# A two-layer recurrent kernel: the second layer 12 steps behind instead of 8, its input products in blocks of eight steps

## The chip, the core and the metric

One Trainium2 chip, of which the kernel uses one core. The metric is the device time of one execution in microseconds (us). TensorE does matrix products, DVE (VectorE) sums and recurrences, ACT (ScalarE) sigmoid and tanh, POOL (GpSimd) the preparation of the inputs, SP (SyncE) issues the transfers.

## The reference

Inputs are x (8 sequences, 512 steps, 256 features), a state of 8 x 256 from which both layers start, and the weights. Each layer's output is added to its input.

```python
def step(carry, xw_t):                 # layer 0, xw_t = x_t @ Wx + b
    prev_h, prev_c = carry
    a = xw_t + prev_h @ Wh
    i = sigmoid(a[:, :H]); f = sigmoid(a[:, H:2*H]); o = sigmoid(a[:, 2*H:3*H]); g = tanh(a[:, 3*H:])
    next_c = f * prev_c + i * g
    next_h = o * tanh(next_c)

def step(h, x_t):                      # layer 1, x_t = x_t + (layer 0's output)
    fused = sigmoid(concat([x_t, h]) @ w_W + w_b)
    hidden_state, output_state = split(fused, 2)
    memory_state = x_t @ wx_W + wx_b + hidden_state * (h @ wh_W + wh_b)
    h_new = output_state * h + (1.0 - output_state) * tanh(memory_state)
```

## The kernel before

The features lie on the partitions: 256 features are two halves (K = 2) of 128, and a step of the 8 sequences is 16 columns. So that float16 products reach float32 accuracy, every weight and every input is split into a high and a low float16 part; each gate half therefore takes four weight tiles (two halves of features, high and low), and the two parts of the moving side lie side by side as columns.

Everything is written out by hand, without loops on the chip: each engine has a function slot(t), called for t = 0 to 519 (lines 650, 310, 444). Slot t holds step t of the first layer and step u = t - LAG of the second, with LAG = 8. tt = t % 8 is the place in a chunk of CH = 8 steps, c = t // 8 the chunk's number.

TensorE's order in a slot (lines 550 to 648), the recurrent part: the i gate with h0's high part (8 matmuls, after the semaphore h0_high); f (8) and g (8) after h0_ready; i with h0's low part (8); o (8) after z_f_ready, since f and o share a bank; then for the second layer, after h1_ready, hid (8), out (8) and cand (8, into b_mem). That is 64 matmuls of 8 to 32 columns.

Between them stand the products that need no recurrent state. They go into PSUM ahead of the steps, and the recurrent matmuls add to them. They are, for a chunk: four biases (one matmul of 256 columns each: `biases_i_hid`, `biases_g_out`, `biases_f_o`, `biases_mem`), which also clear the bank; 40 of `first_inputs`, numbered 0 to 39 (16 for i with 64 columns, then eight each for f, g, o, four a half, with 128 columns); and the second layer's `second_inputs`, 24 for each piece of HC = 4 steps (8 each for mem, hid, out), 64 columns each, so 48 for a chunk. A table of numbers (lines 577 to 648) says which of them stand ahead of hid and which behind cand in each of the eight slots.

There are four kinds of banks, two of each, used by turns (par = c % 2): b_i_hid, b_g_out, b_f_o, b_mem. Both layers use the banks of the same par in a slot. Where a second-layer product is written into a bank that DVE is reading, TensorE first waits (z_hid_ready, z_g_ready, z_out_ready).

DVE's order in a slot (lines 391 to 442): z_f (sum of the parts, line 324), the second layer's new state h1 (scan, line 369), z_g, h1's high part (line 375), f * cell (line 405), h1's low part (line 379, releases h1_ready), z_o, the cell scan (line 412), z_hid, h0's high part (line 419, releases h0_high), h0 itself (line 426), z_out, h0's low part (line 432, releases h0_ready), the memory scan (line 436), and line 440. ACT has the eight sigmoids and tanhs in slot order. POOL prepares pieces of four steps: it adds h0 to x (line 248), splits the sum into the ring x1_parts (line 219), splits x six pieces ahead, and adds h1 to the output piece (line 262), each after a given step's z_out (`calm`). SP stores four pieces at a time.

In slots 1 to 8 ACT and DVE also split the second layer's weights, one piece a slot.

Of the kernel before, what the change touches and what calls it, by code (L numbers as in the profile page):

```python
# [5 lines left out]
def recurrent_layers(nc, x, state0, wx0, wh0, wx1, wh1, biases, out):  # L6
# [8 lines left out]
    B = 8  # L15
# [8 lines left out]
    LAG = CH  # L24
# [10 lines left out]
    with ctx:  # L35
# [26 lines left out]
        XRING = 8  # L62
        x_parts = sb("x_parts", [P, XRING, HC, K, PART, B], F16)
        x1_parts = sb("x1_parts", [P, 2, HC, K, B, PART], F16)
# [24 lines left out]
        def bank(name):  # L89
            return ctx.enter_context(nc.psum_tensor(name, [P, 512], F32))  # L90

# [97 lines left out]
        def _(pool):  # L189
# [46 lines left out]
            AHEAD = 6  # L236
# [4 lines left out]
            for c in range(CHUNKS + 2):  # L241
# [3 lines left out]
                if c < CHUNKS:  # L245
# [5 lines left out]
                    high(c, x1_scaled, x1_part, c % 2, x1_up, x1_hi, x1_split)  # L251
                    calm(t + 1)
                    pool.wait_ge(x1_hi, c + 1)
                    low(x1_scaled, x1_part, c % 2, x1_split)
# [3 lines left out]
                if c >= 2:  # L258
                    pool.wait_ge(h1_whole, (c - 1) * HC)
                    calm(t + 3)  # L260
                    first = ((c - 2) * HC + LAG) % RING
                    pool.tensor_tensor(chunk(c - 2).rearrange("p (t s) -> p t s", t=HC), h1_all[:, first:first + HC, :, 1],  # L262
                                       chunk(c - 2).rearrange("p (t s) -> p t s", t=HC), ALU.add).then_inc(out_ready, 1)
# [50 lines left out]
        def _(dve):  # L314
# [67 lines left out]
            def slot(t):  # L382
# [3 lines left out]
                par = c % 2  # L386
                l0, l1 = t < STEPS, 0 <= u
# [39 lines left out]
                if l1:  # L427
                    dve.wait_ge(out_summed, u + 1)
                    add_parts(z_out, s_out[par][:, tt], z_out_ready)
# [4 lines left out]
                if l1:  # L434
                    dve.wait_ge(mem_terms, 2 * u + 2)
                    V.tensor_tensor_scan(out=mem[:, :], data0=hid_fours[:, :], data1=terms_of(par, tt),  # L436
# [12 lines left out]
        def _(pe):  # L449
# [25 lines left out]
            def first_inputs(c, lo, hi, parts=range(PART)):  # L475
# [5 lines left out]
                if lo == (0 if c == 0 else 2 * PER):  # L481
                    pe.wait_ge(x_split, (c + 1) * CH // HC)
# [13 lines left out]
            def second_inputs(piece, lo, hi):  # L496
                if not 0 <= piece < CHUNKS:
                    return
                u = piece * HC
                par, tt = (u + LAG) // CH % 2, u % CH  # L500
                if lo == 0:
                    if piece == 0:
                        pe.wait_ge(lo_ready["wx1"], 2 * K)
                    pe.wait_ge(x1_split, piece + 1)
# [35 lines left out]
            for biases_into in (biases_i_hid, biases_f_o, biases_g_out, biases_mem):  # L540
# [9 lines left out]
            def slot(t):  # L550
                u = t - LAG
                c, tt = t // CH, t % CH
                par, other = c % 2, (c + 1) % 2
                l0, l1 = t < STEPS, 0 <= u


                late, early = 2 * c - 1, 2 * c
# [5 lines left out]
                if tt == 7:  # L563
                    second_inputs(early, 14, 16)
                if l0:
# [7 lines left out]

# [3 lines left out]
                if c < FULL:  # L577
# [7 lines left out]
                if tt == 0:  # L585
                    first_inputs(c + 1, 16, 18)
                if tt == 1:
                    if t >= STEPS:
                        pe.wait_ge(mem_ready, u)
                    second_inputs(late, 0, 8)  # L590
                    first_inputs(c + 1, 18, 20)
                if tt == 2:
                    first_inputs(c + 1, 20, 22)
                if tt == 3:
                    first_inputs(c + 1, 22, 23)
# [92 lines left out]
```

## Time and profile before

| what | value |
|---|---|
| three runs | 1199.40, 1200.91, 1203.73 us; median 1200.91 |
| profiled execution | 1196.26 us, span 1194.5 us |
| TensorE matmuls | 1165.7 us busy (98% of the span), 38660 of them |
| TensorE weight loads | 1137.8 us (95%) |
| DVE | 1002.4 us (84%), 7723 instructions |
| ACT | 770.8 us (65%) |
| POOL | 320.5 us (27%) |

The span runs from the first to the last record of the profiled execution; the execution's own time lies 1.8 us above it. A matmul's row gives start and modelled length; the matmuls overlap, so the rate at which they go by is read from the start of one group to the start of the next, and the busy share of TensorE says little about whether it is at its limit. Idle times below about 0.15 us don't show in the rows.

### The profile page before, as it was taken

The page shows a single profiled execution, that of the slowest core. Times are in us where ns is not written, and L with a number is a line of the kernel's source. Part 1 is how long each engine was busy: PE and PEld are TensorE (multiplying, and loading weights), DVE is VectorE, ACT ScalarE, POOL GpSimd, SP SyncE. Part 2 cuts the span into 40 slices and gives each one's busy share as a digit, 9 for nine tenths or more (in the row PEclk, how much of TensorE's full clock was granted, in tenths as well). Part 3 has the DMA queues.
Part 4 walks back from the last instruction along what each step waited for, and adds up shares of the span by engine and source line. Part 5 has one row for each costly group of instructions (what it writes and reads, how often), then busy time and mean ns, then how long its engine had stood idle before and what let it go on. Part 6 is the DMA issues. An engine that isn't in the chain of part 4 may idle for free.

```text
span 1194.5 us, 91398 instructions
## 1 busy us (share of the span) xinstructions
PE 1165.7 (98%) x38660; PEld 1137.8 (95%) x38660; DVE 1002.4 (84%) x7723; ACT 770.8 (65%) x4109; POOL 320.5 (27%) x1037
## 2 busy tenths in 40 slices
PE   6999999999999999999999999999999999999995
PEld 5999999999999999999999999999999999999995
DVE  7888888888888888888888888888888888888885
ACT  4666666666666666666666666666666666666663
POOL 4222232232222222222222222222222222222210
PEclk8899999999999999999999999999999999999996
DMA  6000000000000000000000000000000000000000
GB/s 266 4 10 9 10 5 9 10 9 9 10 5 9 9 10 9 5 9 9 10 9 9 5 9 10 9 10 5 10 9 9 10 9 5 10 9 9 10 10 7
DMA packets 6089, 17.93 MB, mean 15 GB/s; under 512 B 784, under 2 KB 4912, under 8 KB 5296
## 3 DMA queue, kind: packets, MB, share of 16 engines
q1 hardware_dynamic: 5472, 12.06, 2.7%
q8 instruction: 304, 4.98, 1.7%
q14 instruction: 105, 0.86, 0.2%
q10 hardware_dynamic: 208, 0.02, 0.0%
HBM read 7.89 MB, written 4.19 MB: 10 GB/s over the span
## 4 chain that ended last, share of the span: by engine, by line
PE 97%; DVE 1%; issue 1%; ACT 0%; DMA 0%; ACTq 0%; POOLq 0%; DVEq 0%
PE b_i_hid L451 32%; PE b_f_o L451 27%; PE b_g_out L451 23%; PE b_mem L451 14%; DMA bias<-biases 0%; DVE mem L436 0%; DVE h_all L369 0%; ACT mix_pairs L308 0%; DVE h_parts L375 0%; DVE h_parts L379 0%; DVE h_parts L419 0%; DVE z_o L324 0%; ACT o_gate L298 0%; ACT t_cell L300 0%; DVE z_f L324 0%
## 5 line engine op out<-in xcount | busy, mean ns | idle before, releaser
L451 PE MATMUL b_i_hid<-h_parts,wh_parts 128*128 128x16 f16 (+2 forms) x12288 | 543.3, 172 | 12.4 <-DVE h_parts L379 9.0
L451 PEld LDWEIGHTS b_i_hid<-h_parts,wh_parts 128*128 128x128 f16 x12288 | 419.8, 96 | 26.8 <-DVE h_parts L379 10.9
L451 PE MATMUL b_f_o<-h_parts,wh_parts 128*128 128x32 f16 (+1 forms) x8192 | 375.4, 177 | 1.4 <-issue 0.7
L451 PE MATMUL b_g_out<-h_parts,wh_parts 128*128 128x32 f16 (+1 forms) x8192 | 360.6, 176 | 0.4
L451 PEld LDWEIGHTS b_g_out<-h_parts,wh_parts 128*128 128x128 f16 x8192 | 278.1, 96 | 1.1 <-issue 0.8
L451 PEld LDWEIGHTS b_f_o<-h_parts,wh_parts 128*128 128x128 f16 x8192 | 274.0, 96 | 4.9 <-issue 2.2
L451 PE MATMUL b_mem<-h_parts,wh_parts 128*128 128x32 f16 (+1 forms) x4096 | 201.5, 191 | 1.6 <-issue 1.3
L324 DVE TENSOR_REDUCE z_hid<-b_i_hid 128x16 f32<-128x32 f32 x512 | 97.9, 191 | 123.3 <-PE b_i_hid L451 123.3
L303 ACT ACTIVATE hid_fours<-z_hid 128x16 f32<-128x16 f32 x512 | 118.7, 232 | 117.4 <-DVE z_hid L324 117.0
L291 ACT ACTIVATE f_gate<-z_f 128x16 f32<-128x16 f32 x512 | 110.6, 216 | 119.5 <-DVE z_f L324 119.0
L298 ACT ACTIVATE o_gate<-z_o 128x16 f32<-128x16 f32 x512 | 110.5, 216 | 103.1 <-DVE z_o L324 101.2
L219 POOL TENSOR_TENSOR x_parts<-x_scaled,x_parts 128x64 f16<-128x64 f32 x256 | 81.4, 318 | 300.3 <-DVE z_out L324 299.7
L451 PE MATMUL b_i_hid<-x_parts,wx_parts 128*128 128x64 f16 x2048 | 157.4, 194 | 0.5 <-issue 0.5
L308 ACT ACTIVATE mix_pairs<-mem 128x16 f32<-128x16 f32 x512 | 118.2, 231 | 55.4 <-DVE mem L436 6.6
L451 PEld LDWEIGHTS b_mem<-h_parts,wh_parts 128*128 128x128 f16 x4096 | 150.9, 98 | 2.6 <-issue 2.1
L436 DVE TENSOR_TENSOR_SCAN mem<-hid_fours,b_mem 128x64 f32<-128x64 f32 x512 | 146.6, 286 | 3.9 <-PE b_mem L451 3.3
L451 PE MATMUL b_f_o<-x_parts,wx_parts 128*128 128x128 f16 x1024 | 144.3, 224 | 0.1
L324 DVE TENSOR_REDUCE z_f<-b_f_o 128x16 f32<-128x32 f32 x512 | 97.7, 191 | 50.7 <-PE b_f_o L451 7.6
L306 ACT ACTIVATE keep_pairs<-z_out 128x16 f32<-128x16 f32 x512 | 111.5, 218 | 18.2 <-DVE z_out L324 0.3
L451 PE MATMUL b_g_out<-x_parts,wx_parts 128*128 128x64 f16 (+1 forms) x1536 | 122.2, 202 | 0.0
L262 POOL TENSOR_TENSOR xs<-h_all,xs 128x64 f32<-128x64 f32 x128 | 41.1, 321 | 277.9 <-DVE z_out L324 274.9
L369 DVE TENSOR_TENSOR_SCAN h_all<-keep_pairs,mix_pairs 128x32 f32<-128x32 f32 x512 | 110.1, 215 | 2.0 <-ACT mix_pairs L308 1.9
(56 smaller groups left out, 2024.1 us busy)
## 6 DMA issues: line engine op xcount, KB each, us to landing
out<-xs SPq DMA_DIRECT2D x32, 128.0 KB, 2.0
xs<-x SPq DMA_DIRECT2D x1, 3840.0 KB, 19.8
stage<-wx SPq DMA_DIRECT2D x1, 1024.0 KB, 5.3
stage<-wh SPq DMA_DIRECT2D x1, 1024.0 KB, 7.2
stage<-wx SPq DMA_DIRECT2D x1, 768.0 KB, 8.6
stage<-wh SPq DMA_DIRECT2D x1, 768.0 KB, 10.0
xs<-x SPq DMA_DIRECT2D x1, 256.0 KB, 3.0
bias<-biases ACTq DMA_DIRECT2D x2, 8.0 KB, 4.7
```

What stands on the lines that cost most here:

```text
L219: pool.tensor_tensor(part(par, 1), batches(scaled), part(par, 0), ALU.subtract).then_inc(done, 1)
L262: pool.tensor_tensor(chunk(c - 2).rearrange("p (t s) -> p t s", t=HC), h1_all[:, first:first + HC, :, 1], chunk(c - 2).rearrange("p (t s) ...
L291: act.activation(f_gate[:, :], z_f[:, :], ACT.Sigmoid, scale=1 / ACC).then_inc(f_ready, 1)
L298: act.activation(o_gate[:, :], z_o[:, :], ACT.Sigmoid, scale=1 / ACC)
L303: act.activation(fourth(hid_fours, 2), z_hid[:, :], ACT.Sigmoid, scale=1 / ACC).then_inc(mem_terms, 1)
L306: act.activation(odd(keep_pairs), z_out[:, :], ACT.Sigmoid, scale=-1 / ACC).then_inc(keep_ready, 1)
L308: act.activation(even(mix_pairs), fourth(mem, 3), ACT.Tanh, scale=-1 / ACC).then_inc(mix_terms, 1)
L324: V.tensor_reduce(halves(z[:, :]), sums.rearrange("p m q b -> p m b q"), AX.X, ALU.add).then_inc(done, 1)
L369: V.tensor_tensor_scan(out=h1_all[:, (u + LAG) % RING].rearrange("p s two -> p (s two)"), data0=keep_pairs[:, :], data1=mix_pairs[:, :], i ...
L436: V.tensor_tensor_scan(out=mem[:, :], data0=hid_fours[:, :], data1=terms_of(par, tt), initial=0.0, op0=ALU.mult, op1=ALU.add).then_inc(mem ...
L451: return nc.tensor.matmul(o, w, rhs, start=start, stop=True, skip_group_check=True)
```

## The change

LAG becomes CH + HC = 12, so there are 524 slots. Since 12 is not a multiple of 8, the second layer has its own place and bank: uu = u % 8 and par1 = (u // 8) % 2. In slots tt = 0 to 3 the two layers use banks of the same par, in tt = 4 to 7 opposite ones. `second_inputs` takes a whole chunk, 24 matmuls of 128 columns, with x1_parts a ring of four pieces instead of two; they all stand in slots tt = 1 to 3, and the first layer's input products in tt = 4 to 7 and 0. The biases of mem move from tt = 3 to tt = 0, those of f and o from tt = 0 to tt = 4. The waits on z_hid, z_g and z_out ahead of the second layer's products are gone, and hid waits for i_ready only where both layers have the same par. POOL's output addition runs three pieces behind instead of two.

```diff
-    LAG = CH
+    LAG = CH + HC
...
-        x1_parts = sb("x1_parts", [P, 2, HC, K, B, PART], F16)
+        x1_parts = sb("x1_parts", [P, X1RING, HC, K, B, PART], F16)
...
-            for c in range(CHUNKS + 2):
+            for c in range(CHUNKS + LATE):
...
-                    add_parts(z_hid, s_hid[par][:, tt], z_hid_ready)
+                    add_parts(z_hid, s_hid[par1][:, uu], z_hid_ready)
...
-            def second_inputs(piece, lo, hi):
-                if not 0 <= piece < CHUNKS:
+            def second_inputs(c, lo, hi):
+                if not 0 <= c < FULL:
                     return
...
-                    o, values = sums[par][:, tt:tt + HC, j], x1_parts[:, piece % 2, :, k]
+                    o, values = sums[par][:, :, j], inputs[:, :, k]
...
-            for biases_into in (biases_i_hid, biases_f_o, biases_g_out, biases_mem):
+            for biases_into in (biases_i_hid, biases_f_o, biases_g_out):
...
+                if c <= FULL:
                     if tt == 0:
+                        if not l0:
+                            pe.wait_ge(h0_high, t)
                         biases_i_hid(other)
-                        biases_f_o(other)
+                        biases_mem(other)
+                    if tt == 1:
+                        second_inputs(c - 1, 0, 5)
                     if tt == 2:
                         biases_g_out(other)
+                        second_inputs(c - 1, 8, 12)
                     if tt == 3:
-                        biases_mem(other)
...
+                        second_inputs(c - 1, 15, 21)
+                if c + 1 < FULL:
+                    if tt == 4:
+                        biases_f_o(other)
+                        first_inputs(c + 1, 24, 28)
+                    if tt == 5:
+                        first_inputs(c + 1, 28, 32)
+                        first_inputs(c + 1, 5, 9)
+                    if tt == 6:
+                        first_inputs(c + 1, 9, 16)
+                        first_inputs(c + 1, 16, 18)
+                    if tt == 7:
+                        first_inputs(c + 1, 35, 40)
...
-                    if l0:
+                    if l0 and par1 == par:
                         pe.wait_ge(i_ready, t + 1)
...
+                if c <= FULL:
+                    if tt == 1:
+                        second_inputs(c - 1, 5, 8)
+                    if tt == 2:
+                        second_inputs(c - 1, 12, 15)
+                    if tt == 3:
+                        second_inputs(c - 1, 21, 24)
+                if c + 1 < FULL:
+                    if tt == 0:
+                        first_inputs(c + 1, 0, 5)
+                    if tt == 4:
+                        first_inputs(c + 1, 18, 21)
+                    if tt == 5:
+                        first_inputs(c + 1, 21, 24)
+                    if tt == 6:
+                        first_inputs(c + 1, 32, 35)
```

What this does to TensorE's order. The first place is the slot tt = 3 in the middle of the program, from the o gate's matmuls to the last before the next slot, as it stood before (names: bank<-moving side, weights; "waits" names the semaphore of the first matmul of a group).

```order
L451 MATMUL b_f_o<-h_parts,wh_parts 128x2x2x8 [waits z_f_ready]
L451 MATMUL b_f_o<-h_parts,wh_parts 128x2x2x8 x7
L451 MATMUL b_mem<-chosen,bias_rows 128x256
L451 MATMUL b_f_o<-x_parts,wx_parts 128x8x2x8
L451 MATMUL b_g_out<-x_parts,wx_parts 128x4x2x8 [waits z_g_ready]
L451 MATMUL b_g_out<-x_parts,wx_parts 128x4x2x8 x3
L451 MATMUL b_i_hid<-h_parts,wh_parts 128x2x2x8 [waits i_ready,h1_ready]
L451 MATMUL b_i_hid<-h_parts,wh_parts 128x2x2x8 x7
L451 MATMUL b_g_out<-h_parts,wh_parts 128x2x2x8 x8
L451 MATMUL b_mem<-h_parts,wh_parts 128x2x2x8 x8
L451 MATMUL b_i_hid<-x_parts,wx_parts 128x4x2x8 [waits z_hid_ready]
L451 MATMUL b_i_hid<-x_parts,wx_parts 128x4x2x8
```

The same slot tt = 3 after the change:

```order
L455 MATMUL b_f_o<-h_parts,wh_parts 128x2x2x8 [waits z_f_ready]
L455 MATMUL b_f_o<-h_parts,wh_parts 128x2x2x8 x7
L455 MATMUL b_i_hid<-x_parts,wx_parts 128x8x2x8
L455 MATMUL b_g_out<-x_parts,wx_parts 128x8x2x8 x5
L455 MATMUL b_i_hid<-h_parts,wh_parts 128x2x2x8 [waits i_ready,h1_ready]
L455 MATMUL b_i_hid<-h_parts,wh_parts 128x2x2x8 x7
L455 MATMUL b_g_out<-h_parts,wh_parts 128x2x2x8 x8
L455 MATMUL b_mem<-h_parts,wh_parts 128x2x2x8 x8
L455 MATMUL b_g_out<-x_parts,wx_parts 128x8x2x8 x3
```

The mem bias and the four-step products (128x4x2x8, 64 columns) have given way to nine eight-step products (128x8x2x8, 128 columns), six ahead of hid and three behind cand, without waits of their own.

The second place is the slot tt = 0 of TensorE after the change, from the o gate on:

```order
L455 MATMUL b_f_o<-h_parts,wh_parts 128x2x8 [waits z_f_ready]
L455 MATMUL b_f_o<-h_parts,wh_parts 128x2x8 x7
L455 MATMUL b_i_hid<-chosen,bias_rows 128x256
L455 MATMUL b_mem<-chosen,bias_rows 128x256
L455 MATMUL b_i_hid<-h_parts,wh_parts 128x2x2x8 [waits i_ready,h1_ready]
L455 MATMUL b_i_hid<-h_parts,wh_parts 128x2x2x8 x7
L455 MATMUL b_g_out<-h_parts,wh_parts 128x2x2x8 x8
L455 MATMUL b_mem<-h_parts,wh_parts 128x2x2x8 x8
L455 MATMUL b_i_hid<-x_parts,wx_parts 128x8x8 [waits x_split]
L455 MATMUL b_i_hid<-x_parts,wx_parts 128x8x8 x4
```

Here the mem bias now stands, in place of the f and o bias and two input products of f.

## Rows read from the trace of the kernel before

**Rows 1.** The page, parts 1 (busy time and share) and 4 (chain that ended last).

```profile
PE 1165.7 (98%) x38660; PEld 1137.8 (95%) x38660; DVE 1002.4 (84%) x7723; ACT 770.8 (65%) x4109; POOL 320.5 (27%) x1037
...
PE 97%; DVE 1%; issue 1%; ACT 0%; DMA 0%; ACTq 0%; POOLq 0%; DVEq 0%
```

**Rows 2.** Timeline, slot tt = 2: start us, length us, engine, line, operation, count.

```profile
415.93 0.37 PE L451 MATMUL b_f_o<-h_parts,wh_parts 128*128 128x32 f16 x8
...
416.33 0.19 DVE L324 TENSOR_REDUCE z_f<-b_f_o 128x16 f32<-128x32 f32 x1
...
416.80 0.27 PE L451 MATMUL b_g_out<-chosen,bias_rows 128*128 128x256 f16 x1
...
416.90 0.17 DVE L379 SCALAR_TENSOR_TENSOR h_parts<-h_all,h_parts 128x16 f16<-128x16 f32 x1
416.91 0.27 PE L451 MATMUL b_f_o<-x_parts,wx_parts 128*128 128x128 f16 x2
...
417.13 0.36 PE L451 MATMUL b_i_hid<-h_parts,wh_parts 128*128 128x32 f16 x8
...
417.53 0.19 DVE L324 TENSOR_REDUCE z_hid<-b_i_hid 128x16 f32<-128x32 f32 x1 [0.23 <-PE b_i_hid L451]
...
417.78 0.29 PE L451 MATMUL b_i_hid<-x_parts,wx_parts 128*128 128x64 f16 x4
...
417.93 0.18 DVE L432 SCALAR_TENSOR_TENSOR h_parts<-h_all,h_parts 128x16 f16<-128x16 f32 x1
...
418.16 0.36 PE L451 MATMUL b_f_o<-h_parts,wh_parts 128*128 128x32 f16 x8
```

**Rows 3.** Timeline, the slot tt = 3 behind it.

```profile
418.56 0.19 DVE L324 TENSOR_REDUCE z_f<-b_f_o 128x16 f32<-128x32 f32 x1
...
419.02 0.38 PE L451 MATMUL b_mem<-chosen,bias_rows 128*128 128x256 f16 x1
...
419.19 0.26 PE L451 MATMUL b_f_o<-x_parts,wx_parts 128*128 128x128 f16 x1
...
419.80 0.19 DVE L324 TENSOR_REDUCE z_hid<-b_i_hid 128x16 f32<-128x32 f32 x1 [0.27 <-PE b_i_hid L451]
```

**Rows 4.** Timeline of TensorE, tt = 2 one chunk later.

```profile
433.85 0.36 PE L451 MATMUL b_f_o<-h_parts,wh_parts 128*128 128x32 f16 x8
```

**Rows 5.** Timeline of TensorE, tt = 1 in the last chunk of the first layer.

```profile
1165.87 0.37 PE L451 MATMUL b_f_o<-h_parts,wh_parts 128*128 128x32 f16 x8
...
1167.07 0.36 PE L451 MATMUL b_i_hid<-h_parts,wh_parts 128*128 128x32 f16 x8 [0.18 <-DVE h_parts L379]
...
1168.10 0.37 PE L451 MATMUL b_f_o<-h_parts,wh_parts 128*128 128x32 f16 x8
```

**Rows 6.** Timeline of TensorE, filler in tt = 1 and in tt = 4.

```profile
414.57 0.39 PE L451 MATMUL b_mem<-x_parts,wx_parts 128*128 128x64 f16 x8
414.80 0.28 PE L451 MATMUL b_f_o<-x_parts,wx_parts 128*128 128x128 f16 x2
414.91 0.36 PE L451 MATMUL b_i_hid<-h_parts,wh_parts 128*128 128x32 f16 x8
...
422.30 0.34 PE L451 MATMUL b_i_hid<-x_parts,wx_parts 128*128 128x64 f16 x6
...
422.68 0.37 PE L451 MATMUL b_f_o<-h_parts,wh_parts 128*128 128x32 f16 x8
```

**Rows 7.** Timeline of DVE, z_f of slots 4, 5 and 8.

```profile
22.79 0.18 DVE L324 TENSOR_REDUCE z_f<-b_f_o 128x16 f32<-128x32 f32 x1
25.21 0.18 DVE L324 TENSOR_REDUCE z_f<-b_f_o 128x16 f32<-128x32 f32 x1
...
31.86 0.18 DVE L324 TENSOR_REDUCE z_f<-b_f_o 128x16 f32<-128x32 f32 x1
```

**Rows 8.** Timeline of DVE, line 369 at both ends of the tail.

```profile
1173.00 0.25 DVE L369 TENSOR_TENSOR_SCAN h_all<-keep_pairs,mix_pairs 128x32 f32<-128x32 f32 x1
...
1191.75 0.22 DVE L369 TENSOR_TENSOR_SCAN h_all<-keep_pairs,mix_pairs 128x32 f32<-128x32 f32 x1 [0.23 <-ACT mix_pairs L308]
```

More of the change, by code:

```diff
@@ L234, in x_low @@
                     low(x_scaled, x_part, c % XRING, x_split)
-            AHEAD = 6
+            AHEAD, LATE = 6, LAG // HC
             pool.wait_ge(dma_x0, 16)
@@ L257, in _ @@
                 x_low(c + AHEAD)
-                if c >= 2:
-                    pool.wait_ge(h1_whole, (c - 1) * HC)
+                if c >= LATE:
+                    n = c - LATE
+                    pool.wait_ge(h1_whole, (n + 1) * HC)
                     calm(t + 3)
-                    first = ((c - 2) * HC + LAG) % RING
-                    pool.tensor_tensor(chunk(c - 2).rearrange("p (t s) -> p t s", t=HC), h1_all[:, first:first + HC, :, 1],
-                                       chunk(c - 2).rearrange("p (t s) -> p t s", t=HC), ALU.add).then_inc(out_ready, 1)
+                    first = (n * HC + LAG) % RING
+                    pool.tensor_tensor(chunk(n).rearrange("p (t s) -> p t s", t=HC), h1_all[:, first:first + HC, :, 1],
+                                       chunk(n).rearrange("p (t s) -> p t s", t=HC), ALU.add).then_inc(out_ready, 1)
         @block.scalar
@@ L428, in slot @@
                     dve.wait_ge(out_summed, u + 1)
-                    add_parts(z_out, s_out[par][:, tt], z_out_ready)
+                    add_parts(z_out, s_out[par1][:, uu], z_out_ready)
                 if l0:
@@ L435, in slot @@
                     dve.wait_ge(mem_terms, 2 * u + 2)
[L436 removed]
+                    V.tensor_tensor_scan(out=mem[:, :], data0=hid_fours[:, :], data1=terms_of(par1, uu),
                                          initial=0.0, op0=ALU.mult, op1=ALU.add).then_inc(mem_ready, 1)
@@ L480, in first_inputs @@
                 values = x_parts[:, at:at + CH // HC].rearrange("p c t k q b -> p (c t) k q b")
-                if lo == (0 if c == 0 else 2 * PER):
+                if lo == 0:
                     pe.wait_ge(x_split, (c + 1) * CH // HC)
@@ L493, in first_inputs @@
                     mm(sums[par][:, :, j], tile("wx0", q, k, tiles[j]), values[:, :, k])
-            def second_inputs(piece, lo, hi):
-                if not 0 <= piece < CHUNKS:
+            def second_inputs(c, lo, hi):
+                if not 0 <= c < FULL:
                     return
-                u = piece * HC
-                par, tt = (u + LAG) // CH % 2, u % CH
+                par = c % 2
+                at = c * CH // HC % X1RING
+                inputs = x1_parts[:, at:at + CH // HC].rearrange("p c t k b q -> p (c t) k b q")
                 if lo == 0:
-                    if piece == 0:
+                    if c == 0:
                         pe.wait_ge(lo_ready["wx1"], 2 * K)
-                    pe.wait_ge(x1_split, piece + 1)
+                    pe.wait_ge(x1_split, (c + 1) * CH // HC)
                 for n in range(lo, hi):
@@ L553, in slot @@
                 par, other = c % 2, (c + 1) % 2
+                par1, uu = u // CH % 2, u % CH
                 l0, l1 = t < STEPS, 0 <= u
-                late, early = 2 * c - 1, 2 * c
                 if l0:
@@ L594, in slot @@
-                if tt == 3:
-                    first_inputs(c + 1, 22, 23)
-                if tt in (2, 3) and 0 <= late < CHUNKS:
-                    if l0:
-                        pe.wait_ge(z_g_ready, t + 1)
-                    else:
-                        pe.wait_ge(z_out_ready, u)
-                    second_inputs(late, 16 + 4 * (tt - 2), 20 + 4 * (tt - 2))
-                if tt == 4:
-                    first_inputs(c + 1, 23, 28)
-                if tt == 5:
-                    first_inputs(c + 1, 28, 34)
```

52 lines of the change are left out of this document (7 added, 45 removed).

## The prediction

> **What bounds the kernel now.** I read the page first, then the matmul and vector rows of single slots in the timeline, then the same rows in the last chunk, where the filler is missing. Words that I use below: a *slot* is one time step t of the hand-written order (512 of the first layer, and the second layer LAG slots behind); tt is its place in a chunk of eight; *filler* is the matmuls that need no recurrent state (the biases and the input products), which the author spread over the slots.
>
> The page says that TensorE is the bound: its matmuls cover 98% of the span and the chain that ended last runs through it for 97% [rows 1]. But matmuls overlap, and waits shorter than their modelled lengths don't show as idle time. A slot shows what holds it. In the slot with tt = 2 the f gate's matmuls start at 415.93, DVE reads their sum (z_f) from 416.33, works through its fixed order and ends h1's low half (line 379) at 416.90 + 0.17 = 417.07; the second layer's hidden matmuls start 0.06 later, at 417.13. Their sum is read from 417.53, h0's low half (line 432) ends at 417.93 + 0.18 = 418.11, and the next slot's f matmuls start 0.05 later, at 418.16 [rows 2]. So there are two links: f to hid, 1.20 us, and hid to the next f, 1.03 us; together 2.23. Both end in a DVE result, not in a queue of matmuls.
>
> The last chunk is the natural test, since the filler for a next chunk falls away there. In its slot tt = 1 no filler stands ahead of the hid matmuls: TensorE sits idle for 0.18 us until line 379 is done, and the link f to hid is still 1.20 us (1165.87 to 1167.07), hid to f still 1.03 (to 1168.10) [rows 5]. With or without filler the slot is 2.23 us. The kernel is held by a chain of latencies, and the filler has been cut to just fit beside it. A whole chunk shows how little is over: from the f matmuls at 415.93 to those eight slots later, at 433.85, it is 17.92 us, 2.24 each, against 8 x 2.23 = 17.84 [rows 2, 4].
>
> How much filler fits? Ahead of hid: from the end of the o gate's issue, 416.80, to 417.13, so 0.33 us. Behind the second layer's 24 matmuls: from 417.78 to the next f at 418.16 is 0.38, of which eight i matmuls are recurrent (0.21, priced below), so 0.17 us [rows 2]. One slot overflows: in tt = 3 z_f starts at 418.56 and z_hid at 419.80, 1.24 us, where slot 2 has 416.33 to 417.53, 1.20 [rows 2, 3]. The strided b_mem bias matmul of that slot takes 0.17 us until its successor starts (419.02 to 419.19), the plain 256-column bias of slot 2 takes 0.11 (416.80 to 416.91). With the 0.04 by which z_hid is late, I count 0.21 for it in all, so that it isn't taken too cheaply where it goes.
>
> **The change part by part.**
>
> *Fewer, wider matmuls.* Per chunk 48 products of 64 columns become 24 of 128. The prices: eight of 64 columns go by in 0.23 us (414.57 to 414.80), 29 ns each; two of 128 columns in 0.11 (to 414.91), 55 ns each. Six of 64 and the eight i matmuls take 0.38 (422.30 to 422.68); less 6 x 29 = 0.17 that leaves 0.21 for the eight [rows 6]. So 48 x 29 = 1.39 us becomes 24 x 55 = 1.32 us: 0.07 us of TensorE's time per chunk, 4.5 us over 64 chunks, and only if TensorE's time were what the slot waits for. It isn't, so I enter 0 for this part. Could the wide form be dearer in b_mem, whose writes are strided? The 64-column form writes the same pattern, and 128 columns of it go by in two times 29 = 58 ns; that is the upper bound, 55 the lower.
>
> *Where the filler now stands.* With these prices the new load ahead of hid, cover 0.33, is: tt 0: 0.11 + 0.21 = 0.32; tt 1: 5 x 55 = 0.28; tt 2: 0.11 + 4 x 55 = 0.33; tt 3: 6 x 55 = 0.33; tt 4: 0.11 + 4 x 55 = 0.33; tt 5: 4 x 55 + 4 x 29 = 0.34; tt 6: 7 x 29 + 2 x 55 = 0.31; tt 7: 5 x 55 = 0.28. Behind the second layer, cover 0.17: five of 64 columns, 0.15, in tt 0, three of 128 columns, 0.17, in tt 1 to 6, nothing in tt 7. Everything fits to about 0.01 us, and the overflow of tt 3 is gone, because the b_mem bias moves to tt 0 and its 0.21 us has only one plain bias beside it. Gain: 0.04 us x 63 chunks = 2.5 us. Ends: 0 if another slot overflows in its place; 8 x 0.01 x 62 = 5 us if every slot falls to the bare 2.23 and none overflows.
>
> *Waits taken away.* The waits on z_hid, z_g and z_out ahead of second-layer products go, and i_ready is asked for only in tt 0 to 3. z_hid, for instance, is read long before line 432 ends [rows 2], so none of them came last. 0.
>
> *The longer lag.* The loop runs over 512 + LAG slots: 520 become 524. Slots with both layers fall from 504 to 500, slots with the first layer alone rise from 8 to 12, and those with the second alone from 8 to 12. Both-layer slot: 2.24 us, as above. First layer alone: from slot 5's z_f at 25.21 to slot 8's at 31.86, three slots, 6.65 us, 2.22 each [rows 7]; it saves almost nothing against a full one. Second layer alone: line 369 runs from 1173.00 to 1191.75 over eight slots, 18.75 us, 2.34 each [rows 8]. These are no shorter although they hold 24 matmuls, which is once more a chain of latencies. The extra slots come to 4 x 2.22 + 4 x 2.34 - 4 x 2.24 = 8.9 + 9.4 - 9.0 = **+9.3 us**. This is on the path by construction: nothing else runs beside the tail. Bounds for the four first-layer slots: the three at 2.22 also prepare a piece of the second layer's weights, which slots 9 to 11 don't, so I allow 0.1 less, 2.12 (my estimate from these rows); and 2.42, the dearest one, slot 4 (22.79 to 25.21), which meets much filler as slots 9 to 11 will [rows 7]. That is -0.4 and +0.8 us.
>
> *Other queues.* POOL's additions stay at the same slots: its output addition comes one piece later (LATE = 3) but is due at the same t, since the second layer is as much later. DVE's and ACT's order is unchanged, and SP's output stores depend on the same additions. The prologue loses one bias matmul, about 0.1 us.
>
> **Sum.** 1196.26 us is the profiled execution (span 1194.5 and 1.8 around it). +9.3 - 2.5 - 0.1 = +6.7, so 1203.0 us for an execution like the profiled one. That one lies 4.65 us below the median of the runs (1200.91); on the median the same difference gives 1200.9 + 6.7 = **1207.6**.
>
> **A rule of the skill against the row.** [Rows 1] have TensorE as the busiest engine. The Trainium skill (Perfetto Trace Analysis, section Identifying the Most-Contended Engine) tells to judge TensorE by the busy share of its weight loads, and under Optimizing Tensor Performance that larger matmuls are more efficient than smaller ones. By that, halving the second layer's input matmuls relieves the bound. The trace does not bear it out here: the last chunk's idle TensorE has slots as long as the full ones [rows 5].
>
> **The rivals.**
>
> *A. TensorE's count is the bound.* For: 98% and 97% [rows 1]. If each matmul left out gave back its 29 ns, 1,536 of them are 44.5 us, and the time is 1200.9 - 44.5 + 9.3 = 1165.7. Against: rows 5 and 6, where twice the columns cost twice the time. 4%.
>
> *B. The chain itself gets shorter because the layers now lie in different banks.* In tt 4 to 7 the second layer now works in the bank set that the first does not use. If DVE's reads or the hid matmuls were slowed by the other layer's traffic in the same bank, half of the slots would lose that. The change breaks even once these 250 slots gain 6.7 / 250 = 0.027 us each, and is faster by 0.3% from 0.041 on. At 0.06 us, the lag between line 379's end and the hid matmuls [rows 2], it is 250 x 0.06 = 15 us: 1192.6. Against: where most of the other layer's filler is gone, both links have kept their length [rows 5]. 4%.
>
> *C. The cover is too short.* Everything rests on 0.33 and 0.17 us. If the wide products cost 58 ns, tt 2 and 3 go over by 0.01 to 0.02 ahead of hid and tt 1 to 3 by up to 0.01 behind it; with a change-over of 0.02 us lost in each of six slots, 0.12 x 62 = 7.5 us comes on top: 1215.1. For: in tt 3 one misjudged matmul already cost 0.04. 12%.
>
> *D. More is given back.* All slots fall to 2.23 or a little below, and the first-layer slots cost 2.12: 1207.6 - 2.5 - 0.4 = 1204.7, which with 2.22 us slots (62 x 8 x 0.01 = 5 us less) goes down to 1199.7; most of that can't be told from no change. 12%.
>
> **How the numbers follow.** The forecast itself (1205 to 1211) has 68%, A 4, B 4, C 12, D 12. The three runs of before differ by 4.3 us among themselves, so differences below 0.3% (3.6 us) can't be told from no change; that scatter moves some of the forecast's weight to "same". Slower by over 0.3%: most of the forecast, 0.60, and C, 0.12: 0.72. Faster: A, most of B: 0.07. Same: the rest, 0.21. Leaving out A, B and the far end of C, the range is 1200.5 to 1215.0.
>
> **What would show it.** Right: 524 slots; in the middle f to f 2.23 to 2.24 us, z_f to z_hid 1.20 in tt 3; the chunk at 17.84 to 17.90 us instead of 17.92; the second layer's 128-column products at 55 to 58 ns; twelve slots at the end of 2.3 us each. Wrong: a chunk below 17.7 us (A or B), with hid starting earlier than 1.19 us after f; or above 17.95 with idle DVE ahead of z_hid or z_f in tt 1 to 6 (C); or a tail whose slots are much shorter than 2.3 us.

## The result, and the profile after

| | before | changed |
|---|---|---|
| median of six runs | 1201.80 us (1199.40 to 1205.25) | 1192.62 us (1192.01 to 1193.04) |
| ratio | | 0.992, 95% interval 0.9901 to 0.9939 |
| profiled execution | 1196.26 us, span 1194.5 | 1193.04 us, span 1191.3 |

The change makes the kernel 9.2 us faster, where 6.7 us slower was forecast. The runs also lie much closer together: 1.0 us from the lowest to the highest instead of 5.9.

The page after, parts 1 and 3, and the line of part 3 that the page of before had in its place:

```profile
PE 1160.8 (97%) x37125; PEld 1116.4 (94%) x37125; DVE 1006.1 (84%) x7723; ACT 769.4 (65%) x4109; POOL 320.4 (27%) x1037
...
q8 instruction: 291, 4.77, 1.7%
```

```profile
q8 instruction: 304, 4.98, 1.7%
```

1,535 matmul records are gone, TensorE's shares of the span are almost as before (97% and 94%, where [rows 1] have 98% and 95%), and the queue that brings in instructions moved 291 packages instead of 304.

**The steady slots are as forecast.** Timeline of the changed kernel, slots tt = 1 to 3 of a chunk in the middle (start us, length us, engine, line, operation, count):

```profile
392.33 0.19 DVE L327 TENSOR_REDUCE z_f<-b_f_o 128x16 f32<-128x32 f32 x1
...
392.80 0.44 PE L455 MATMUL b_mem<-x_parts,wx_parts 128*128 128x128 f16 x5
392.90 0.17 DVE L382 SCALAR_TENSOR_TENSOR h_parts<-h_all,h_parts 128x16 f16<-128x16 f32 x1
393.13 0.37 PE L455 MATMUL b_i_hid<-h_parts,wh_parts 128*128 128x32 f16 x8
...
393.53 0.19 DVE L327 TENSOR_REDUCE z_hid<-b_i_hid 128x16 f32<-128x32 f32 x1 [0.23 <-PE b_i_hid L455]
...
393.78 0.33 PE L455 MATMUL b_mem<-x_parts,wx_parts 128*128 128x128 f16 x3
393.94 0.35 PE L455 MATMUL b_i_hid<-h_parts,wh_parts 128*128 128x16 f16 x8
394.16 0.36 PE L455 MATMUL b_f_o<-h_parts,wh_parts 128*128 128x32 f16 x8
...
396.79 0.19 DVE L327 TENSOR_REDUCE z_f<-b_f_o 128x16 f32<-128x32 f32 x1
...
398.00 0.19 DVE L327 TENSOR_REDUCE z_hid<-b_i_hid 128x16 f32<-128x32 f32 x1 [0.23 <-PE b_i_hid L455]
...
399.03 0.19 DVE L327 TENSOR_REDUCE z_f<-b_f_o 128x16 f32<-128x32 f32 x1
```

Line 382 is the old line 379. It ends at 393.07 and hid starts 0.06 later, as in [rows 2]; hid to f is 1.03 us. Three products of 128 columns in b_mem take 0.16 us, 53 ns each. In slot 3 z_f to z_hid is 1.21 us (396.79 to 398.00), where [rows 3] had 1.24, and the slot 2.24.

**The tail is as forecast too.** Timeline of DVE in the changed kernel, line 372 (the old 369), in the tail of slots with the second layer alone; twelve slots take 28.34 us (1160.19 to 1188.53), 2.36 each. Before, eight took 18.75 [rows 8]: +9.6 us. The granted clock is 0.50 (1.2 GHz) through this tail and from 1174 to 1190 us of the old one. In e1 (an experiment below) it was 1.00 from 1179 to 1182 us, and the two tail slots that begin at 1178.66 and 1180.83 took 2.17 and 2.24 us; so part of a tail slot's length goes with the clock, which the forecast took over in its 2.34 us without saying so.

```profile
1160.19 0.22 DVE L372 TENSOR_TENSOR_SCAN h_all<-keep_pairs,mix_pairs 128x32 f32<-128x32 f32 x1 [0.23 <-ACT mix_pairs L311]
...
1162.63 0.22 DVE L372 TENSOR_TENSOR_SCAN h_all<-keep_pairs,mix_pairs 128x32 f32<-128x32 f32 x1 [0.23 <-ACT mix_pairs L311]
...
1188.53 0.23 DVE L372 TENSOR_TENSOR_SCAN h_all<-keep_pairs,mix_pairs 128x32 f32<-128x32 f32 x1 [0.23 <-ACT mix_pairs L311]
```

**Where the time went.** I split both profiled executions at the same events (z_f of slots 0, 16 and 496, line 369 or 372 for the last state ahead of the tail, and the last of all). The rows of z_f at slots 0, 16 and 496, before and then after:

```profile
13.83 0.19 DVE L324 TENSOR_REDUCE z_f<-b_f_o 128x16 f32<-128x32 f32 x1 [0.68 <-PE b_f_o L451]
...
50.71 0.19 DVE L324 TENSOR_REDUCE z_f<-b_f_o 128x16 f32<-128x32 f32 x1
...
1137.12 0.19 DVE L324 TENSOR_REDUCE z_f<-b_f_o 128x16 f32<-128x32 f32 x1
```

```profile
13.95 0.19 DVE L327 TENSOR_REDUCE z_f<-b_f_o 128x16 f32<-128x32 f32 x1 [0.69 <-PE b_f_o L455]
...
50.03 0.19 DVE L327 TENSOR_REDUCE z_f<-b_f_o 128x16 f32<-128x32 f32 x1
...
1124.03 0.19 DVE L327 TENSOR_REDUCE z_f<-b_f_o 128x16 f32<-128x32 f32 x1
```

| stretch | before, us | after, us | difference |
|---|---|---|---|
| to z_f of slot 0 | 13.83 | 13.95 | +0.1 |
| slots 0 to 16 | 36.88 | 36.08 | -0.8 |
| slots 16 to 496 | 1086.41 | 1074.00 | **-12.4** |
| slot 496 to the state ahead of the tail | 35.88 | 36.16 | +0.3 |
| tail | 18.75 | 28.34 | +9.6 |
| rest | 2.75 | 2.77 | 0.0 |

The state ahead of the tail is at 1173.00 in [rows 8], and at 1160.19 after.

The middle holds the surprise. Of its 480 slots before, 432 last under 2.31 us, 2.241 on average, and 48 last longer, up to 3.07; the excess of those 48 over the average is 10.7 us. After, one slot is long, by 0.2 us, and the others average 2.237. So -1.9 us come from the clean slots and **-10.5 us from long slots that are gone**.

What a long slot is made of. Timeline of the kernel before, in its longest slot:

```profile
752.71 0.27 PEld L451 LDWEIGHTS b_mem<-h_parts,wh_parts 128*128 128x128 f16 x7
...
753.78 0.22 PE L451 MATMUL b_mem<-h_parts,wh_parts 128*128 128x32 f16 x2 [0.72 <-issue]
753.78 0.10 PEld L451 LDWEIGHTS b_mem<-h_parts,wh_parts 128*128 128x128 f16 x1 [0.81 <-issue]
```

In the middle of one group of eight, in which no matmul waits for anything, TensorE stands still for 0.8 us. The bracket says "issue": nothing in the profile released it. The waits of the weight-load rows (what was waited for: us in total, times, longest) show the larger of these stops, before and then after:

```profile
PEld b_i_hid L451 <- issue: 10.7, 9, 8.3
...
PEld b_f_o L451 <- issue: 2.4, 11, 0.3
PEld b_mem L451 <- issue: 2.1, 6, 0.8
PEld b_g_out L451 <- issue: 0.8, 4, 0.2
```

```profile
PEld b_i_hid L455 <- issue: 10.0, 3, 8.5
```

One wait of 8.3 to 8.5 us belongs to the start of the kernel. The others, 29 of them before, are stops in the middle of the work. I took the matmuls' and weight loads' records in order, with the few others that TensorE has, and numbered them: 77,834 before, which is 304.04 times 256, as many as the 304 packages of the instruction queue, so a package is 256 instructions. From slot 14 to the end of the middle, the record of before has 25 gaps over 0.25 us from the start of one weight load to the start of the next, and **all 25 lie at number 192 or 193 of 256**. The stops come with the period of the packages, not at any place in the algorithm; I take the constant offset of 192 for the place in my count at which a package begins; that alone isn't shown. The Trainium skill (Runtime: NRT & Kernel Launch, section Instruction fetch mechanics) has the engines' instructions brought in by blocks of 256 and the cost of a boundary as mostly hidden; the count here agrees with the 256, and the cost is hidden at most boundaries only: 10.7 us were not.

The trace also has the transfer of each package, and ties the stops to it. In the longest stop the transfer ran from 751.04 to 752.34 us, and TensorE went on at 753.78, 1.44 us after it. Among the 285 boundaries of the middle before the change, 32 have a gap over 0.2 us; TensorE goes on 1.29 to 1.79 us after the landing there (median 1.42), their transfers took 1.21 us on average against 1.07 for the others, and nowhere in the trace is a boundary passed less than 1.2 us after the landing. From the start of a transfer to the boundary that needs it, it is 2.74 us on average before the change and 3.18 after it. I call this the *lead*.

### The profile page after: what moved, and what is told of

It reads as the page before. It is cut to its first block, busy times and chain, and to the rows that moved or that the text cites. A ratio compares the mean times of both kernels' runs of the same rounds, so it can differ in the third digit from the quotient of the medians.

```text
span 1191.3 us, 88070 instructions
## 1 busy us (share of the span) xinstructions
PE 1160.8 (97%) x37125; PEld 1116.4 (94%) x37125; DVE 1006.1 (84%) x7723; ACT 769.4 (65%) x4109; POOL 320.4 (27%) x1037
## 4 chain that ended last, share of the span: by engine, by line
PE 96%; DVE 2%; ACT 1%; issue 0%; DMA 0%; ACTq 0%; POOLq 0%; DVEq 0%
PE b_i_hid L455 33%; PE b_f_o L455 27%; PE b_g_out L455 23%; PE b_mem L455 14%; DMA bias<-biases 0%; DVE mem L440 0%; DVE h_all L372 0%; ACT mix_pairs L311 0%; DVE h_parts L378 0%; DVE h_parts L382 0%; DVE z_o L327 0%; ACT o_gate L301 0%; DVE h_parts L423 0%; DVE z_f L327 0%; ACT t_cell L303 0%
## 5 line engine op out<-in xcount | busy, mean ns | idle before, releaser
L455 PEld LDWEIGHTS b_i_hid<-h_parts,wh_parts 128*128 128x128 f16 x12288 | 427.0, 96 | 57.9 <-DVE h_parts L382 32.8
L455 PE MATMUL b_i_hid<-x_parts,wx_parts 128*128 128x64 f16 (+1 forms) x1536 | 122.2, 203 | 0.0
L265 POOL TENSOR_TENSOR xs<-h_all,xs 128x64 f32<-128x64 f32 x128 | 41.1, 321 | 283.0 <-DVE z_out L327 280.0
L250 POOL TENSOR_TENSOR xs<-h_all,xs 128x64 f32<-128x64 f32 x128 | 40.7, 318 | 262.5 <-DVE z_out L327 241.1
L303 ACT ACTIVATE t_cell<-cell 128x16 f32<-128x16 f32 x512 | 111.0, 217 | 0.1
```

Of the source, the lines that this page charges most:

```text
L265: pool.tensor_tensor(chunk(n).rearrange("p (t s) -> p t s", t=HC), h1_all[:, first:first + HC, :, 1], chunk(n).rearrange("p (t s) -> p t s ...
L303: act.activation(t_cell[:, :], odd(cell), ACT.Tanh).then_inc(cell_tanh, 1)
L455: return nc.tensor.matmul(o, w, rhs, start=start, stop=True, skip_group_check=True)
```

## The experiments

Long slots are those of 2.31 us and more among slots 16 to 495, their excess that over the mean of the others; both are counted in the profiled execution from all 480 z_f rows, and they hold that one execution only. "Stops" are gaps over 0.25 us from the start of one weight load to that of the next, from slot 14 on, as above. They leave out a regular wait of the lag-12 kernels, once a chunk in slot tt = 0, where the first load of hid stands 0.28 to 0.39 us behind that of the mem bias and waits for h1's low half. The lead is the mean over all boundaries of the middle, those with a stop included. Matmuls are per chunk. The ratio is estimated from all runs of both kernels, not from the two medians.

| kernel | matmuls, lag | median us | long slots, excess us | stops | lead us | ratio to before, same chip |
|---|---|---|---|---|---|---|
| before | 604, 8 | 1201.8; 1206.3; 1195.2; 1209.5 | 48, 10.7 | 25 | 2.74 | |
| changed | 580, 12 | 1192.6 | 1, 0.2 | 0 | 3.18 | 0.992 (0.9901 to 0.9939) |
| e1_split24 | 604, 12 | 1202.7 | 46, 11.2 | 25 | 2.83 | 0.9948 (0.9919 to 0.9976) |
| e2_split12 | 592, 12 | 1195.5 | 14, 2.8 | 5 | 2.99 | 0.9882 (0.9841 to 0.9923) |
| e3_skip24 | 580, 8 | 1185.6 | 14, 2.9 | 8 | 2.95 | 0.9803 (0.9763 to 0.9844) |
| e5_moved | 604, 8 | 1205.7 | 73, 17.9 | 42 | 2.72 | 0.9986 (0.9957 to 1.0016) |
| e4_skip12 | 592, 8 | 1186.5 | 7, 2.0 | 4 | 3.01 | 0.9917 (0.9887 to 0.9947) |
| e7_split48 | 628, 12 | 1207.9 | 72, 15.9 | 36 | 2.65 | 1.011 (1.0066 to 1.0153) |
| e8_waits | 580 and waits, 12 | 1204.6 | 44, 10.7 | 25 | 2.79 | 1.0071 (1.0048 to 1.0093) |
| e6_pool | 580, 12 | 1188.3 | 0, 0 | 0 | 3.19 | 0.9938 (0.9914 to 0.9962) |
| e9_changed | 580, 12 | 1193.0 | 7, 1.8 | 4 | 3.13 | 0.9852 (0.9826 to 0.9879) |
| e11_pool | 580, 12 | 1189.5 | 1, 0.1 | 0 | 3.11 | 0.9824 (0.9793 to 0.9855) |
| e10_pool_before | 604, 8 | 1208.3 | 104, 24.6 | 57 | 2.66 | 0.9977 (0.9951 to 1.0003) |

The four medians of before belong to the result, whose chip is not on record, and to three chips: that of e1, e2, e3 and e5; that of e4, e6, e7 and e8; that of e9, e10 and e11.

**Number of instructions or lag and banks: e1, e2.** Both keep all of the change but the number of matmuls. The diff is e1's; in e2 only the products with an even n are halved (`if n % 2 == 0`).

```diff
-                    mm(o, tile("wx1", q, k, tiles[j]), values)
+                    halves_of = (0, CH // 2, CH) if True else (0, CH)
+                    for first, last in zip(halves_of, halves_of[1:]):
+                        mm(o[:, first:last], tile("wx1", q, k, tiles[j]), values[:, first:last])
```

> The changed kernel, with each of the second layer's 24 input matmuls of a chunk issued as two of 64 columns, so 48 again: lag 12, the new places and the new banks stay, TensorE has 604 matmuls a chunk again instead of 580. Theory S (TensorE's instructions come in too slowly at 604 matmuls a chunk, now and then it stands for want of them; at 580 never): about 11 us of such stops come back, 1192.6 + 11 = 1203 to 1205, and slots longer than 2.31 us are back in the trace (the changed kernel has 2 after slot 16, the kernel before about 50). Rival L (lag, banks or the waits left out did away with the stops): no such slots, 1192.6 to 1195 (the 0.01 us by which 12 x 29 ns overflows in slot 3 included).

> The changed kernel, with only every second of those 24 matmuls issued as two halves: 592 matmuls a chunk. Theory S: between the two, a few stops, 1193 to 1199, if the number decides gradually; 1193 if there is a threshold above 592. Rival L: 1192.6 to 1194.

Measured: 1202.7 and 1195.5 us, the first just under the 1203 to 1205 of S, the second within its range. With 604 matmuls at lag 12, new places and new banks, the long slots are back, 46 of them with 11.2 us, and the clean ones stay at 2.236 us. The same columns are computed as in the changed kernel. With 592 a quarter of that excess remains. So the number of matmuls brings stops and takes them away, and theory L falls as the whole explanation.

It doesn't fall as a part of it. On the chip of e1 the kernel before takes 1206.3 us. With as many stops as that, e1 would have to be slower than it by what the lag costs, some 7 us; it is 3.6 us faster. By an estimate (the median less what the profiled execution would take without its excess) the stops cost the kernel before 20.7 us on that chip (1206.3 - 1185.6) and e1 9.7 (1202.7 - 1193.0). With 604 matmuls in both, about half of the stops went with the rest of the change: the lag, the banks, the new places, and the waits. Of the latter the trace has 512 as instructions of their own on TensorE before the change and 255 in e1 and the changed kernel. No run takes these apart. e5 and e10 agree: 604 matmuls at lag 8 have 73 and 104 long slots, at least as many as 628 at lag 12 (e7, 72).

Of e1's 25 stops all lie at number 192 or 193 of 256. Its long slots stand mostly at tt = 3 and 4 (29 of 46), behind the three slots in which all split products stand (64 matmuls and 16, 15 and 18 more); before, where the filler was even, they were spread over all eight places. That fits a density of instructions over a few slots as what matters; no run changes the density alone.

**The same number at lag 8: e3, e4.** Lag, places, banks and waits of the kernel before. The diff is e3's; e4 leaves out the products with n % 4 == 1.

```diff
                 for n in range(lo, hi):
+                    if n % 2 == 1:
+                        continue
                     sums, tiles = ((s_mem, MEM), (s_hid, HID), (s_out, OUT))[n // PER]
```

> The kernel before, with 24 of the 48 input matmuls of the second layer left out in each chunk (the output is not the reference's): lag 8, old places, old banks, old waits, 580 matmuls a chunk. Theory S: the stops vanish, and slot 3 loses its overflow: 1201.8 - 11 - 2.5 = 1188 (1187 to 1191). Rival L: the stops stay, 1199 and up, with some 50 slots over 2.31 us.

> The kernel before with every fourth of its 48 input matmuls of the second layer left out, 12 a chunk (the output is not the reference's): 592 matmuls at lag 8. Theory S: between the kernel before and the one with 24 left out (1185.6), at the few stops that 592 had at lag 12: 1187 to 1191, 10 to 25 long slots. If the number does not matter: 1200 and more.

Measured: 1185.6 and 1186.5 us, both a little under the 1187 us at which the ranges of S began, and far from the 1199 and more of its rival. These two also leave out TensorE's time for the products, and e3 loses the overflow of slot 3 (its clean slot there is 2.229 us). The stops don't vanish as they did at lag 12, though: 14 and 7 long slots, where none, and 10 to 25, were expected. The expected order (more left out, fewer stops) isn't resolved between these two, which ran on different chips.

**Instructions that compute nothing: e8.**

```diff
                     recurrent(s_cand[par1], uu, CAND, "wh1", h1_parts).then_inc(mem_terms, 1)
+                    for _ in range(6):
+                        pe.wait_ge(bias_ready, 1)
```

> The changed kernel, with six waits behind cand in each slot that has a second layer, all on a semaphore that has been up since the start: 48 more TensorE instructions a chunk of the same 64 bytes, no matmul more. Theory S in its narrow form (it is the instructions' bytes that come in too slowly, whatever they are): stops as with 604 matmuls a chunk, 1200 to 1206, the instruction queue's traffic back at some 4.96 MB and over 30 slots above 2.31 us. Rival M (matmuls and weight loads of 64 columns are what TensorE can't keep up with): no such slots, 1192.6, or a constant addition to every slot if the waits themselves cost time.

Measured: 1204.6 us, 12 us over the changed kernel's median (1192.6 and 1193.0 us in its two sets of runs, neither on this chip), with the same 37,125 matmuls. The clean slots are unchanged (2.2365 us), so the waits cost nothing by themselves. Page and waits of e8:

```profile
PE 1163.2 (97%) x37125; PEld 1115.4 (93%) x37125; DVE 1007.4 (84%) x7723; ACT 771.0 (64%) x4109; POOL 321.1 (27%) x1037
...
q8 instruction: 297, 4.87, 1.7%
```

```profile
PEld b_i_hid L455 <- issue: 23.2, 20, 8.6
...
PEld b_g_out L455 <- issue: 3.1, 8, 0.7
PEld b_f_o L455 <- issue: 2.4, 8, 0.6
...
PEld b_mem L455 <- issue: 0.8, 2, 0.6
```

Rival M falls: it isn't the matmuls' own work. But the narrow form of S misses as well. The six waits became three instructions a slot (1,537 more instructions in all, 297 packages, as many as e2 has), not six, and yet they bring four times e2's excess. The bytes that come in are not the whole measure; an instruction with a wait counts for more here than a matmul's. The lead has shrunk with it, from e2's 2.99 us to 2.79. What a wait costs inside TensorE's sequencer no row shows.

**More of them: e7.** The split of e1, and the same for the first layer's 128-column products; the diff shows the latter.

```diff
-                    mm(sums[par][:, :, j], tile("wx0", q, k, tiles[j]), values[:, :, k])
+                    for first, last in ((0, CH // 2), (CH // 2, CH)):
+                        mm(sums[par][:, first:last, j], tile("wx0", q, k, tiles[j]), values[:, first:last, k])
```

> The changed kernel with all 128-column input matmuls, the first layer's too, issued as two of 64 columns: 628 matmuls a chunk at nearly the same columns per chunk. Theory S: if some 75.5 matmuls (151 instructions) in 2.24 us is just beyond what comes in, 78.5 need 2.30 to 2.33 us in every slot, stops in most chunks, 1225 to 1250. Rival M: TensorE's filler grows by 24 x 3 ns = 0.07 us a chunk, 1193 + up to 5 us.

Measured: 1207.9 us, and the clean slots are still 2.236 us. Both expectations missed: M, because the stops are back in force, and my figure for S, because it took the supply for a fixed rate. 78.5 matmuls a slot come in within 2.24 us in 408 of 480 slots. What fails is single boundaries, more of them than with 604 at lag 12 (72 long slots against 46). The picture that fits all of this: a package is on its way while TensorE works off the instructions that it has, its arrival now and then takes longer, and the lead is what covers it. The table bears this out: the six kernels with a lead of 2.65 to 2.83 us have 44 to 104 long slots, the three at 2.95 to 3.01 have 7 to 14, the four from 3.11 on have 0 to 7. Why the lead is what it is in each (instructions to a slot, waits, places) isn't taken apart.

**The term for slot 3: e5.**

```diff
                 if tt == 3:
-                    first_inputs(c + 1, 22, 23)
...
                 if tt == 7:
                     second_inputs(early, 20, 24)
+                    first_inputs(c + 1, 22, 23)
```

> The kernel before, with one 128-column input matmul of the first layer (number 22) moved from slot 3, ahead of hid, to the end of slot 7. Number of instructions unchanged at 604. The term of my sum for slot 3: z_f to z_hid there falls from 1.24 to 1.20 us and the slot from 2.267 to 2.23, 63 x 0.038 = 2.4 us less: 1199.4; the stops stay at some 50 long slots (both S and L). If slot 7 overflows by it, nothing is gained.

Measured: the clean slot 3 falls from 2.267 to 2.230 us, as expected, and slot 7 grows by 0.003. But the time is 1205.7 us against 1206.3, ratio 0.9986 with an interval that holds 1, and the profiled execution has 73 long slots with 17.9 us. The gain of 2.4 us didn't reach the median, and both figures expected, 1199.4 us and some 50 long slots, missed. In one execution the larger number could be chance; e10 below shows the same.

**POOL beside DVE: e6, e11, e10.** The clean slots tt = 0 and 4 last 2.256 us before, 2.265 and 2.249 after, the others 2.22 to 2.24 (but for slot 3 before). Timeline of the changed kernel (as e9), slot tt = 0:

```profile
390.48 0.19 DVE L327 TENSOR_REDUCE z_f<-b_f_o 128x16 f32<-128x32 f32 x1
...
390.91 0.26 POOL L218 CAST x_parts<-x_scaled 128x64 f16<-128x64 f32 x1
390.96 0.22 DVE L409 TENSOR_TENSOR cell_terms_at<-f_gate,cell 128x16 f32<-128x16 f32 x1
391.10 0.16 DVE L382 SCALAR_TENSOR_TENSOR h_parts<-h_all,h_parts 128x16 f16<-128x16 f32 x1
```

The experiment holds POOL's copy back by one slot.

```diff
-            def high(c, scaled, part, par, up, done, split):
+            def high(c, scaled, part, par, up, done, split, later=None):
...
+                if later is not None:
+                    calm(later)
                 pool.wait_ge(up, c + 1)
...
-                    high(c, x1_scaled, x1_part, c % X1RING, x1_up, x1_hi, x1_split)
-                    calm(t + 1)
+                    high(c, x1_scaled, x1_part, c % X1RING, x1_up, x1_hi, x1_split, t + 1)
...
+                calm(t + 2)
                 x_high(c + AHEAD)
-                calm(t + 2)
-                x_low(c + AHEAD)
                 if c >= LATE:
...
+                x_low(c + AHEAD)
```

> The changed kernel with POOL's work placed otherwise: the copy of x1's high part and of x's high part no longer run into the slots tt = 0 and tt = 4 but behind the next slot's z_out, and x's low part behind the output addition. My reading that those two slots are 0.02 to 0.035 us longer than the others because POOL runs beside DVE's lines for f * cell and h1's low half: they fall to 2.23, 62 x 0.05 = 3.3 us less, 1189.3. Rival (they are longer for another reason, such as the 16-column f matmuls or the two biases): 1192.6, or more if the copy now disturbs DVE elsewhere.

> The changed kernel with POOL's copies moved, once more, beside the changed kernel on the same chip: 62 x (0.035 + 0.025) = 3.7 to 4.4 us less than it, 1188.2.

The same slot with the copy moved (e11):

```profile
389.18 0.19 DVE L328 TENSOR_REDUCE z_f<-b_f_o 128x16 f32<-128x32 f32 x1
...
389.65 0.18 DVE L410 TENSOR_TENSOR cell_terms_at<-f_gate,cell 128x16 f32<-128x16 f32 x1
389.74 0.17 DVE L383 SCALAR_TENSOR_TENSOR h_parts<-h_all,h_parts 128x16 f16<-128x16 f32 x1
```

f * cell takes 0.18 us instead of 0.22, and h1's low half starts 0.56 us after z_f instead of 0.62. Slots 0 and 4 fall to 2.230 and 2.222 us. Measured: 1188.3 us, and beside the changed kernel on one chip 1189.5 against 1193.0, 3.5 us less, a little under the 3.7 to 4.4 expected. This version is faster than both kernels of the case.

> The changed kernel itself, on one chip with the next two and the kernel before. Theory S: stable within 1 us of 1192.6 wherever it runs, while the kernel before moves by chip (medians of 1195, 1202 and 1206 us so far).

> The kernel before with the same move of POOL's copies: its slots 0 and 4 fall from 2.256 to 2.23, 62 x 0.052 = 3.2 us less in the clean slots. Theory S: the same 604 matmuls now have 17.87 us instead of 17.92, so the stops stay (10 us or more); in all 0 to 4 us less than the kernel before, and not below 1190 as the changed kernel with this move.

e9 shows how steady the changed kernel is: 1193.0 us on a chip where the kernel before takes 1209.5 (1203.6 to 1215.7), so the ratio is 0.985 there instead of 0.992. It isn't wholly free of stops, 4 in that trace. e10 is the counterpart: with 604 matmuls the same move of POOL's copies shortens slots 0 and 4 to 2.223 and 2.232 us; the clean slots fall from 2.241 to 2.236 us on average, 2.4 us in all, and the median falls by 1.2 (the interval of the ratio holds 1), while the profiled execution has 104 long slots with 24.6 us, more than any other. A shorter clean slot with as many instructions made more stops in e10 and e5; their leads are 2.66 and 2.72 us against 2.74. That fits, and two cases of one execution each don't prove it.

## Why the prediction was wrong

- *A chain of latencies bounds the slot.* Right. In the clean slots both links kept their length (1.20 and 1.03 us) with 580 matmuls a chunk, with 604 (e1) and with 628 (e7). One label was wrong: the slot of [rows 5] is tt = 5 (slot 509), not tt = 1. In the real tt = 1 of that chunk eight b_mem products stand ahead of hid, and the link is 1.20 us there as well (1156.93 to 1158.13), so the reading holds.
- *Fewer, wider matmuls: 55 ns per 128 columns, entered as 0.* The price was right. **The step "I enter 0 for this part" is what failed.** It priced the matmuls by the time that they take in TensorE and asked whether TensorE's time is waited for. They also are instructions that have to be there. The profiled pair lost stops worth 10.5 us; e1 undoes this part alone and brings 10 us back (1202.7 against 1192.6 us, on different chips, the changed kernel's time being the same to 0.4 us in both of its sets of runs).
- *Where the filler stands, -2.5 us.* -1.9 in the clean slots. Slot 3 fell by 0.034 us, but slot 0, where the mem bias now stands, grew by 0.009. The bias is not to blame: in e11, with the same two biases in it, slot 0 lasts 2.230 us; the pair fits once POOL's copy is out of the way. In the changed kernel h1's low half ends where it did (0.775 and 0.774 us after z_f) and z_hid is read 0.007 later (1.236 and 1.229); why is open.
- *Waits taken away, 0.* Not shown, and doubtful. The term asks only whether a wait came last. In e8 1,536 wait instructions that never came last brought 12 us, and the change takes away 257; they may have a share in what e1 leaves unexplained (3.6 us under the kernel before on one chip, where the lag alone should put it some 7 above). They weren't tried by themselves.
- *The longer lag, +9.3.* The tail gave +9.6, and +0.3 ahead of it. The first 16 slots came out at -0.8 rather than -0.1: slots 8 and 9, the first with both layers, lasted 2.70 and 2.68 us before. The stretches of both kernels there (us, busy time of PE, PEld, DVE, ACT and POOL, granted clock, DMA share, GB/s), before and then after:

```profile
33.00:36.00 3.00, 3.00 (x94) 3.00 (x92) 1.97 (x15) 1.63 (x9) 0.89 (x3) 0.50 0.02 5
```

```profile
33.00:36.00 3.00, 2.89 (x55) 2.37 (x54) 1.79 (x11) 1.21 (x7) 1.00 (x4) 0.50 0.02 5
...
42.00:45.00 3.00, 3.00 (x106) 3.00 (x104) 2.46 (x21) 2.06 (x11) 0.89 (x3) 1.00 0.00 0
```

  Both have a granted clock of 0.50 (1.2 GHz) from 33 to 36 us. Before, these were slots with both layers, 0.45 us longer than the later ones, most likely by it; the changed kernel has slots with the first layer alone there (slots 8 and 9, 2.39 and 2.25 us), and meets its first slots with both layers at the full clock.
- *Sum.* Without the stops the parts come to 0.1 - 0.8 - 1.9 + 0.3 + 9.6 = +7.3 us, against +6.7 forecast. The forecast was a good sum of an incomplete list.
- *From the profiled execution to the median.* I carried the difference over unchanged. The stops make that wrong: before, the median lies 5.5 us above the profiled execution, after, 0.4 below it. The remaining 6 us of the 9.2 come from there. That these are stops too wasn't seen, since those runs have no trace; that e1 and e8, with as many stops, scatter by 7.6 and 8.4 us and the changed kernel by 1.0 speaks for it.
- *Rivals.* A (each matmul left out gives back its 29 ns) came out on the right side for a wrong reason: the gain is not in proportion, since 12 of the 24 bring three quarters of it (e2) and the clean slots give nothing. B, C and D did not happen. B's figure, 1192.6, is the measured time by chance: in tt 4 to 7, where B wanted 0.06 us a slot, the clean slots are 2.234 us on average before and after.
- The two signs were there to be read: the rows that end in "<-issue", and a scatter of 4.3 us between the three runs, which I treated as the measurement's own.

## What to carry to other kernels

A kernel written out in full with 70 to 80 small matmuls in 2.2 us can lose a per cent to its own instructions: look for waits put down to "issue" in the middle of a group, count the slots that are longer than the rest, and take a scatter between runs as a term of the sum. There, one wide matmul for two narrow ones is worth having although TensorE's time for it is the same, and a wait that is always met isn't free. A chain of latencies and a supply of instructions are two bounds at once: shortening the first can feed the second (e10), so reduce the number of instructions first.

## What the runs showed of the hardware

- TensorE's instructions come in packages of 256 (77,834 instructions, 304 packages; 74,507 and 291 after), and its unexplained stops lie at one place of the package: 25 of 25 gaps over 0.25 us before at number 192 or 193, 25 of 25 in e1, 42 of 42 in e5, 57 of 57 in e10, 24 of 25 in e8, 35 of 36 in e7.
- A package's transfer took 1.08 us on average and up to 1.67 before the change. In no trace was a boundary passed less than 1.19 us after the landing, and long slots become rare as the mean time from a transfer's start to its boundary grows from 2.65 to 3.19 us.
- Waits that were met long ago, three instructions a slot, brought 12 us (e8) without lengthening one clean slot.
- The kernel before has medians of 1195, 1206 and 1209 us on three chips, and the changed one hardly moves (1192.6 and 1193.0).
- A slot with the second layer alone took 2.36 us at a granted clock of 0.50, and 2.17 and 2.24 in e1 where one slot ran wholly and the next for its first half at 1.00.
- POOL's copy of 128x64 beside DVE's product of 128x16 lengthened the latter from 0.18 to 0.22 us and delayed what follows by 0.06 (e9, e11).
